# SP's load queue in another order in an attention and mixture-of-experts kernel

### What is the reference?

```python
xn = layer_norm(x, g1, b1)
q = (xn @ Wq).reshape(B, S, H, dk).transpose(0, 2, 1, 3)     # H = 16, dk = 16
k = (xn @ Wk).reshape(B, S, H, dk).transpose(0, 2, 1, 3)
v = (xn @ Wv).reshape(B, S, H, dk).transpose(0, 2, 1, 3)
scores = jnp.einsum('bhqd,bhkd->bhqk', q, k) / np.sqrt(dk)
attn = jax.nn.softmax(scores, axis=-1)
o = jnp.einsum('bhqk,bhkd->bhqd', attn, v)
o = o.transpose(0, 2, 1, 3).reshape(B, S, D) @ Wo
x = x + o
```

### Which lines change?

Only the order of the DMA issues in the SP block differs. At the start, queries and keys of heads 0 and 1 are issued ahead of those of heads 2 and 3. Within the loop over heads, the queries for head j + 3 are issued in step j behind the shift rows of head j + 1; until now they were issued ahead of the keys of the same head, at the end of the step before. The last rows of Wo are loaded in step 13, not in step 4. Every DMA keeps its source, destination and size.

```diff
--- before.py
+++ after.py
@@ -401,24 +401,28 @@
 
             sp.wait_ge(tile_ready, CUT_A)
             sp.wait_ge(part3_done, 3)
-            for j in range(SLOTS):
+            for j in range(2):
                 load_queries(j)
             sp.wait_ge(part3_done, 5)
-            for j in range(SLOTS):
+            for j in range(2):
+                load_keys(j)
+            for j in range(2, SLOTS):
+                load_queries(j)
                 load_keys(j)
             sp.wait_ge(part3_done, len(UNITS))
             load_shift(0)
             for j in range(NH):
-                if j == SLOTS:
+                if j == NH - SLOTS + 1:
                     for u in range(TH):
                         sp.dma_start(wo_last[VW * u:VW * u + DK, :, 0:D],
                                      a["Uo"][D - DIRECT * DK:D, :].rearrange("(n r) d -> r n d", n=DIRECT))\
                             .then_inc(wo_last_loaded, 16)
                 if j + 1 < NH:
                     load_shift(j + 1)
+                if 0 < j < NH - SLOTS + 1:
+                    load_queries(j + SLOTS - 1)
                 if j + SLOTS < NH:
                     sp.wait_ge(st_ready, T * (j + 1))
-                    load_queries(j + SLOTS)
                     load_keys(j + SLOTS)
             for t in range(TH):
                 sp.wait_ge(out_done, t + 1)
```

### Where does the old version spend its time?

One profiled execution on the slowest core, in us unless ns is written; L12 is line 12 of the kernel. 1 busy time (PEld: TensorE's weight loads), 2 busy tenths in 40 slices (PEclk: granted clock), 3 DMA queues, 4 the chain that ended last, 5 costly groups with the idle time before them and its releaser, 6 DMA issues.

```text
span 328.0 us, 6307 instructions; the slowest of 8 cores (321.7 to 328.0 us)
## 1 busy us (share of the span) xinstructions
PE 302.7 (92%) x2476; PEld 218.6 (67%) x2476; DVE 214.3 (65%) x423; ACT 186.3 (57%) x343; POOL 69.9 (21%) x73
## 2 busy tenths in 40 slices
PE   8979889999999999998799999899999999989980
PEld 4868778988989988977553444344444446668970
DVE  4674736235255875793498888688888873665576
ACT  1537869369559077147206777577777777433440
POOL 2131200820860035142500000000000000121462
PEclk9997979999999999999999999999999999998996
DMA  6920074000001000001530343323332200000001
GB/s 170 296 82 1 12 214 128 0 2 0 2 0 32 2 0 3 1 0 26 77 45 8 45 56 51 47 39 46 50 54 38 38 1 2 2 0 2 0 1 64
DMA packets 11711, 13.43 MB, mean 41 GB/s; under 512 B 2593, under 2 KB 9121, under 8 KB 11682
## 3 DMA queue, kind: packets, MB, share of 16 engines
q1 hardware_dynamic: 11680, 13.03, 19.1%
q10 hardware_dynamic: 2, 0.00, 0.0%
HBM read 7.75 MB, written 0.52 MB: 25 GB/s over the span
## 4 chain that ended last, share of the span: by engine, by line
PE 76%; DVE 11%; ACT 4%; issue 3%; POOL 2%; SPq 2%; DMA 0%; DVEq 0%; POOLq 0%; ACTq 0%
PE banks L105 13%; PE banks L107 13%; PE banks L106 13%; PE banks L1324 10%; PE banks L1296 8%; PE banks L1313 8%; PE banks L1230 2%; PE banks L1179 2%; DVE maxima L881 2%; ACT f L511 2%; DVE x_in L99 1%; PE banks L1185 1%; PE banks L1333 1%; POOL vh L478 1%; PE banks L1078 1%
## 5 line engine op out<-in xcount | busy, mean ns | idle before, releaser
L644 ACT ACTIVATE probs<-banks 128x512 f32<-128x512 f32 x128 | 75.9, 597 | 44.1 <-PE banks L1313 40.0
L881 DVE TENSOR_REDUCE maxima<-banks 128x1 f32<-128x1024 f32 x64 | 77.9, 1223 | 19.4 <-PE banks L1296 17.5
L1313 PE MATMUL banks<-q_stack,k_stack 98*128 98x512 bf16 x128 | 48.5, 384 | 1.8 <-DMA q_stack<-squares 1.4
L1296 PE MATMUL banks<-k_stack,q_stack 96*128 96x512 bf16 x128 | 38.4, 381 | 3.8 <-issue 1.9
L1324 PE MATMUL banks<-probs,vh 128*32 128x128 f32 x1024 | 41.2, 279 | 0.0
L1324 PEld LDWEIGHTS banks<-probs,vh 128*32 128x32 f32 x1024 | 24.1, 109 | 24.7 <-issue 14.3
L704 DVE TENSOR_TENSOR wide_lo<-f,wide_hi 128x512 fp32r<-128x512 f32 x32 | 24.0, 759 | 22.6 <-ACT wide_hi L504 22.6
L478 POOL COPY vh<-rows_v 128x128 f32<-128x128 f32 x16 | 4.6, 293 | 104.8 <-PE banks L1324 104.8
L1313 PEld LDWEIGHTS banks<-q_stack,k_stack 98*128 98x128 bf16 x128 | 13.1, 103 | 18.6 <-issue 8.6
L511 ACT ACTIVATE f<-banks,columns 128x512 f32<-128x512 f32 x20 | 13.9, 696 | 19.6 <-PE banks L107 15.3
L1296 PEld LDWEIGHTS banks<-k_stack,q_stack 96*128 96x128 bf16 x128 | 10.9, 98 | 15.1 <-DVE maxima L881 6.0
(11 more groups left out here) (217 smaller groups left out, 690.1 us busy)
## 6 DMA issues: line engine op xcount, KB each, us to landing
k_stack<-k_parts SPq DMA_DIRECT2D x16, 96.0 KB, 2.7
x_in<-in_x SPq DMA_DIRECT2D x4, 256.0 KB, 4.8
w_raw<-in_W2T SPq DMA_DIRECT2D x1, 1024.0 KB, 8.6
w_raw<-in_W3T SPq DMA_DIRECT2D x1, 1024.0 KB, 10.4
xT_raw<-in_U SPq DMA_DIRECT2D x1, 1024.0 KB, 9.2
qk<-in_U SPq DMA_DIRECT2D x1, 1024.0 KB, 6.8
k_stack<-k_parts SPq DMA_DIRECT2D x16, 64.0 KB, 2.7
q_stack<-q_parts SPq DMA_DIRECT2D x16, 48.0 KB, 2.2
```

The lines of the kernel that those rows point to most:

```text
L644: act.activation(probs[:, n % (2 * T), :], banks[:, ST + n % 2, :], ACT.Exp).then_inc(exp_done, 1)
L881: dve.tensor_reduce(maxima[:, j % 2, q:q + 1], banks[:, 2 * ((step - 1) % 2):2 * ((step - 1) % 2) + 2, :], AX.XY, ALU.max).then_inc(max_re ...
L1296: mm = pe.matmul(banks[:, 2 * ((step - 1) % 2) + c, :], q_stack[0:STACK, slot, P * q:P * q + P], k_stack[0:STACK, slot, HALF * c:HALF * c ...
L1313: pe.matmul(banks[:, ST + n % 2, :], k_stack[0:rows, slot, P * kt:P * kt + P], q_stack[0:rows, slot, :], start=True, stop=True).then_inc(s ...
```

### How fast was the old version?

| what | us |
| --- | --- |
| time, median of 3 runs (lowest to highest) | 331.14 (330.92 to 332.73) |
| profiled execution: its own time | 330.42 |
| profiled execution: span of the slowest core (2) | 328.0 |
| spans of the eight cores | 321.7 to 328.0 |
| busy in the span: PE / DVE / ACT / POOL | 302.7 / 214.3 / 186.3 / 69.9 |
| SP: twelve query issues for heads 0 to 3 | 149.81 to 158.71 |
| SP: twelve key issues for heads 0 to 3 | 158.75 to 166.32 |
| SP: first shift rows of head 0 issued at | 168.82 |
| SP: the four issues for the last rows of Wo | 203.14 to 205.12 |

### Faster or slower?

The edit hardly moved the run time (+0.4%).

The changed kernel takes 332.66 us (331.07 to 333.35) against 330.97 us (329.29 to 339.68) for the kernel before, both medians of 20 runs: a ratio of 1.004 with a 95% interval of 1.002 to 1.0059. It is slower by 0.2 to 0.6%. The ratio is taken over the fast runs (the 339.68 us is not one of them) and is not the quotient of the two medians, which differ by 1.7 us.

What follows compares the result with a forecast made beforehand. TensorE was taken to set the pace in the attention over heads, at 6.72 us a head, apart from few waits caused by SP's queue. 1.9 + 1.44 - 1.4 = 1.9 us gained gave 329.2 us, range 327.3 to 331.0.

Steps and rivals of the forecast that it cites:

- All three parts of the change: Start: 1.9 us gained; rows of Wo: 1.44 us gained; queries behind shift rows in steady heads: 1.4 us lost.
- the cost of the cycle: Steady heads: maxima, shift, queries and next head's maxima form a cycle; 1.4 us lost over twelve heads, scatter of issues included.
- The ordinary head: Steady heads: the cycle is about 0.1 us longer than TensorE's 6.72 us a head, 1.2 us over twelve heads.
- The landing of the last load: Steady heads: the third query issue starts at about 184.35 and lands 1.8 us later, at 186.15; TensorE wants it at 186.08.
- all scatter: Steady heads: scatter of the issues takes the loss over twelve heads from 1.2 us to 1.4 us.
- strongest way to the other side: Steady heads: cycle loses 0.45 us a head through slower issues or landings, 5.4 against 3.3 gained, 333.2 us; slower: chance 0.07.
- Head 0's keys sent earlier: Start: keys sent at 156.87, not 158.75, put the first matmul on them at 160.6; about 1.9 us gained.
- Head 0's shift rows: Start: they go out 0.5 us earlier, not 1.9, and land just as TensorE wants them; nothing taken off.
- The rows of Wo: Their four issues pushed one shift load back and TensorE waited; loading at head 13 gains 1.44 us.
- That the load was free there: Rows of Wo: at head 13 the queue has no keys left to load, so the whole 1.44 us is gained.

### Why was the prediction wrong?

The forecast was 329.2 us, 1.9 us faster; the kernel came out at 332.66 us, 1.3 us slower by the ratio of 1.004 on 331 us. All three parts of the change were named with the right sign. The sum failed by the size of one term.

**Main cause.** Queries of the head three further on were put behind the shift rows, and the issue of those waits for VectorE's maxima. That ties maxima, shift issues, query issues, landing of the queries and the next head's maxima into a closed cycle of 6.92 us, where TensorE alone needs 6.72 us a head. With only the queries put back in their old place, the stage of the 16 heads fell from 111.95 to 107.18 us, 4.8 us, and the kernel took 326.3 us, 0.9907 of the time of the kernel before. With only the queries put behind the shift rows in the kernel before, the time rose to 332.51 us, a ratio of 1.0102. With the query loads moved ahead of the shift rows, but left behind the keys, the stage was 107.19 us, the time 326.54 us and the ratio 0.9924. So the 4.8 us are due to the place behind that wait, and to nothing else in the change.

**The failed step: the cost of the cycle, 1.4 us forecast, 4.8 us measured.** It was mis-sized in two ways.

- The ordinary head was put 0.1 us over TensorE's pace, 1.2 us for twelve heads. It was 0.2 us over, 2.4 us in all. Every piece is a little longer than the estimate had it. In one head after: 189.66 - 188.31 = 1.35 us for the two shift issues, 192.84 - 189.66 = 3.18 us from the first query issue to the matmul that wants the last, 195.23 - 192.84 = 2.39 us from there to the next shift issue; together 6.92 us. The forecast's figures give 1.30, 3.14 and 2.35 us for the same pieces, 6.79 us. The landing of the last load was as read, 1.81 us against 1.8; what was missing is a few hundredths of a microsecond between the steps, and the answer sought was a tenth, twelve times over.
- The rest, 2.4 us, is slow issues. Roughly every third head one query issue in SP's queue took 0.8 to 1.7 us, not the usual 0.6, and such a head took 7.0 to 8.0 us. The forecast allowed 0.2 us for all scatter. In the kernel before such issues were there too, and the trace showed them (on core 7 of it, key issues of 1.57 us at 206.09 and 1.31 us at 226.79; core 2, from which the forecast was read, had a single one over 0.75 us in the heads, 1.12 us at 187.34), but they fell into slack: on core 2 the queue waited 17.6 us in eleven waits for TensorE, the longest 2.3 us. In a cycle that sets the pace there is no slack, and each slow query issue is paid in full. A slow key issue was still free, as the keys go out in the time before the next maxima: in the changed kernel one of 1.80 us on core 5, at 184.30, lay in a head of 6.92 us. With one of three query loads taken out of the cycle, so that it had some 0.45 us to spare, the ordinary heads were back at 6.72 us and only the slow issues showed (108.67 us for the stage).

The forecast had named this as its strongest way to the other side, at 0.45 us a head instead of 0.1; it came to 4.8 / 12 = 0.4 us. The mistake was the weight given to it, a chance of 0.07 for slower, and a range that ended at 331.0.

**Head 0's keys sent earlier, with no queries of heads 2 and 3 ahead of them: 1.9 us forecast, 1.3 us measured.** From GpSimd's last part of the keys to the first head matmul the stage went from 4.40 to 3.11 us on average. The forecast was read from core 2, and held for it. The twelve query issues of that core took 8.90 us, with one slow issue of 1.8 us among them; three of the eight cores had none, and there TensorE waited less. The start of the kernel before on core 1:

```profile
147.81 7.54 SPq L365 DMA_DIRECT2D q_stack<-q_parts  x12
155.39 7.39 SPq L357 DMA_DIRECT2D k_stack<-k_parts  x12
...
159.24 0.59 PE L1296 MATMUL banks<-k_stack,q_stack 96*128 96x512 bf16 x2 [0.69 <-issue]
```

Here TensorE idled 0.69 us where core 2 had 1.93 us. The new order takes a slow issue off the path as well: in the trace after, core 7 had it among its six query issues (4.61 us) and was still done 2.4 us before the keys were ready. Head 0's shift rows gained less than its keys, which took nothing worth naming back, as forecast: the next stage went from 10.07 to 10.13 us.

**The rows of Wo: 1.44 us forecast, 1.5 us measured.** The head that took 8.23 us, with the load of Wo's rows ahead of its shift rows, took 6.72 us when the queries were in their old place and Wo's rows were loaded in step 13. That the load was free there was right too: in that kernel head 14 took 6.72 us.

**The sum as it was.** 1.3 + 1.5 us gained, 4.8 us lost: 2.0 us slower by the traces, 1.3 us (0.7 to 2.0) by the ratio.

### What carries over to other kernels?

When an issue is moved behind a wait in an in-order queue, look for the cycle it may close (who makes what the wait needs, and does that need what stands behind it), and compare the cycle's length with the pace of the engine that sets the time. If the two are within a few tenths of a microsecond, count the slow issues at full price: they cost nothing while the queue has slack and everything when it has none. Read a start-up wait on all cores before its length is taken from one.

### What did the runs show of the hardware?

Slow issues coincide with the fetch of instructions. The page of the changed kernel's DMA traffic for 216 to 222 us on core 7, where an issue took 1.6 us, has in section 3

```profile
q8 instruction: 1, 0.02, 1.3%
q14 instruction: 1, 0.01, 0.5%
```

and for the next 223 to 229 us, with all issues at 0.6 us, no instruction packet. The four slow issues of that core in the stage of the heads began at 197.27, 218.43, 240.89 and 262.09 us, and packets of 16 KB of queue 8 at 196.70, 218.36, 240.40 and 261.57 us. On all eight cores of that execution each of the 35 issues from 168 us on that took over 0.75 us began between 0.1 us before and 0.6 us after the start of such a packet. They also have fixed places in SP's program: of the 132 issues for the heads, the 75th or 76th, the 99th or 100th and the 123rd or 124th were slow on every core, 24 apart, though one place is reached up to 4.6 us later on one core than on another. Other packets of that queue fell beside issues of usual length. This is a coincidence in time and in place; its cause was not tried. The Trainium skill, in "Runtime: NRT & Kernel Launch", section "Instruction fetch mechanics", says that each sequencer fetches its program in blocks of 16 KB through a DMA queue of its own, and that crossing a block is mostly hidden. The size of queue 8's packets agrees (queue 14's are of 8 KB). If these are the crossings of SP's program, they were not hidden in it: they made an issue up to 1.2 us longer.

The end of the kernel, which the change does not touch, takes either 45.2 or 46.7 us on a core. The difference is TensorE's clock. On core 2 of the kernel before (46.8 us) the granted clock was 0.83 in the 10 us from 294 us on; on core 0 (45.2 us) it was 1.00 in the like stretch. The 0.83 is a mean: from 294.4 to 297.8 us the clock was 0.50 (1.2 GHz), and 1.00 (2.4 GHz) before and after. In the six profiled executions, with eight cores each, every core with the longer end has one such stretch, 12.7 to 14.2 us after the last transposed scores begin, and no core with the shorter end has one. With the loop's queries in their old place all eight cores had the longer end, with one query load ahead of the shift rows seven had the shorter one, which hides most of the 1.5 us between their heads' stages (107.18 and 108.67 us) in the times (326.3 and 326.94 us). What decides whether the clock falls stays open: in the 8.4 us before that stretch TensorE was busy for 7.51 us on core 2, and for 7.52 us on core 0, where it did not fall.
